# A decoder layer on one core: B and C gated first, a router over both halves of the tokens, new instruction sequences

## What was changed

The gate of B and C has its own count on the semaphore `xbc`; the score matmul waits for this count alone, and the transposes of x wait for the second. The router compares the two token halves in one operation each, with bf16 compare results, and joins three pairs of operations; the softplus of dt joins one pair. The strings of TensorE, ScalarE, VectorE and GpSimd and the bank table are new; SyncE's string is as before.

```diff
--- before.py
+++ after.py
@@ -78,27 +78,27 @@
 
 ORDERS = {
     "PE": (
-        "0000000aaaaaab0000001200101003100222001110000011b01111bc3b11330111011011222000022222120122101022"
-        "2120c1b2c0bc0212330032d12212121333332131031001310133231cc33100332023d211301332132000000d20d03221"
-        "2223020dd002220021000131321030210320233000020110200100101013113023323222231122113311311331312313"
-        "2122312211113221123133233321331233212321311332233232323222323233233333333333"
+        "0000000aabaaaa0000010211100320200230303b00b1110c0000101111b1110011101101122210000222222021210122"
+        "2120c1b2c0bc0212330032d12212123132333131031001310133231cc33103032023d31121303213203000002d020d22"
+        "2123020dd002220021000310130213020020120000002001101111230113303232233222313212113311311331311332"
+        "1232121111232122123123323331213311212332133223323323232322233233233333333333"
     ),
     "ACT": (
-        "00112233000000aaaaaab00000000010001200001121100000111b1bbbbc111113311101011122220000222222012220"
-        "012221110ccccc2000002223333d12121222113333331010113330000000000000133311111333322d323122333dddd2"
-        "222122222200000200111111111111100332003002222222222222330300000000000033333333311111113113333333"
-        "3333333112112222122111221112222113332122111333323322332233222223333333333333"
+        "00112233000000aabaaaa0000100100020003203b000bbbb1111c0000011111111101110101112222000022222200122"
+        "212221110ccccc2000002223333d12121222113333331010113330000000000000133311111333322d3231223332dddd"
+        "222212222200000200111111111111100300300232222222222222000000000000033333333333311111113113333333"
+        "3333333111122212211122122112222111111233322332332332233223322223333333333333"
     ),
     "DVE": (
-        "aaabbbcccddd0000000000a12000001103000122000021000011111aa33011000001bb11131111112222220000111112"
-        "2222200022211111122cb0c0022322223333302011113333222220311130333c3300010331133331122220000000d000"
-        "3d33333122222200d2200100111100200200223333220000110001001011101110333222222232223311331111113333"
-        "1133112222111221122313333332213331221332113312233233222332332223333233333333"
+        "aaabbbcccddd000000000012110031000a220330002aa0030010000111110b00000b1111111111111222222111100002"
+        "2222000222211111122cb000c22322223333302011112222233330311130333c33100033011333311222230000000333"
+        "33d000d222122200d2200100001111000022220000020000112011111011133330223332222232223311331111113333"
+        "1133112211122122122313322333311333122112331223323323322233233223333233333333"
     ),
     "POOL": (
-        "aaabbbcccddd00000000000000a1111111122222222000000333333330000000aa1111110110000000000000bbb11111"
-        "12222221111122222211111111111111c2cc200002222233333323322222222222220333300303000000000000000000"
-        "000333331111d3dd33333333333331222211111111111111111111111120000000000000002222222222222222222222"
+        "aaabbbcccddd0000000000000011111111222222220033333333a0000aa00000001111110b0000000000000bb1111111"
+        "11111122222222222211111111111111c220000cc2222233333322222222222222330333303030033333000000000000"
+        "00000000111133333333333333ddd1222211111111111111111111111100000000000000022222222222222222222222"
         "2233333333111111111111111333333333333333333333222222222222222333333333333333"
     ),
     "SP": (
@@ -179,18 +179,18 @@
 BANK_OF = {
-    "ctx": "3 5 5 6", "xk_p": "6 2 1 6", "xk_s": "3 6 6 3", "xv": "4 2 0 0", "l1b": "6 5 6 0", "dta": "6 6 5 5",
+    "ctx": "3 3 6 6", "xk_p": "6 1 1 6", "xk_s": "4 2 6 0", "xv": "5 4 0 2", "l1b": "6 2 4 4", "dta": "6 4 6 0",
...
@@ -358,7 +358,7 @@
         h4 = x1
         hT = xnT
         rt = per_batch("rt", [P, 4, T, NR], n=2)
-        cmp_ = per_batch("cmp", [P, 2, NR * NR], n=1)
+        cmp_ = per_batch("cmp", [P, 2, T * NR * NR], BF16, n=1)
         rsum = per_batch("rsum", [P, 2, T], n=1)
         gates = per_batch("gates", [P, T, NR])
         NG = 3
@@ -549,12 +549,13 @@
             def ssd_a(t, b):
 
                 step, tok, n = f"s{t}a", slice(t * P, (t + 1) * P), T * b + t
-                pe.wait_ge(s["xbc"], b + 1)
+                pe.wait_ge(s["xbc"], 2 * b + 1)
                 claim(WORK_AT, step, b, 0)
                 g = work(step, b, 0)
                 mm(g[:, 0:SEQ - t * P], xbc[b][:, XF, tok], xbc[b][:, XF + 1, t * P:SEQ], start=True, stop=True)\
                     .then_inc(s["g_ps"], 1)
                 claim(WORK_AT, step, b, 1)
+                pe.wait_ge(s["xbc"], 2 * b + 2)
                 for f in range(XF):
                     last = nc.tensor.transpose(work(step, b, 1)[:, f * P:(f + 1) * P], xbc[b][:, f, tok], ident)
                 last.then_inc(s["xtok_ps"], 1)
@@ -1150,13 +1151,14 @@
                 dve.wait_ge(s["dt_exp"], b + 1)
 
                 then(vec.tensor_scalar(S[:, 1, :], S[:, 2, :], 1.0, None, ALU.add))
-                then(vec.tensor_scalar(S[:, 4, :], S[:, 1, :], -1.0, None, ALU.add))
-                then(vec.tensor_tensor(S[:, 4, :], S[:, 2, :], S[:, 4, :], ALU.subtract))
+                then(vec.scalar_tensor_tensor(out=S[:, 4, :], in0=S[:, 1, :], scalar=-1.0, in1=S[:, 2, :], op0=ALU.add,
+                                              op1=ALU.subtract))
                 then(vec.reciprocal(S[:, 1, :], S[:, 1, :]))
                 then(vec.tensor_tensor(S[:, 4, :], S[:, 4, :], S[:, 1, :], ALU.mult))
                 then(vec.scalar_tensor_tensor(out=S[:, 0, :], in0=S[:, 0, :], scalar=0.0, in1=S[:, 3, :],
                                               op0=ALU.max, op1=ALU.add))
-                then(vec.tensor_tensor(dt_t[b][:, :, :].rearrange("p t h -> p (t h)"), S[:, 0, :], S[:, 4, :], ALU.add))
+                then(vec.tensor_tensor(dt_t[b][:, :, :].rearrange("p t h -> p (t h)"), S[:, 0, :], S[:, 4, :],
+                                       ALU.subtract))
                 vec.tensor_tensor(dA[b][:, :, :], dt_t[b][:, :, :],
                                   a_row[:, :].unsqueeze(1).to_broadcast([P, T, NHM]), ALU.mult)\
                     .then_inc(s["dA"], 1)
@@ -1185,7 +1187,7 @@
             def xbc_gate(b):
                 bc = dtx[b][:, :].rearrange("p (f n) -> p f n", f=CF - XF)
                 dve.wait_ge(s["tanh_xbc"], 2 * b + 1)
-                silu(xbc[b][:, XF:CF, :], bc, conv[b][:, XF:CF, :])
+                silu(xbc[b][:, XF:CF, :], bc, conv[b][:, XF:CF, :]).then_inc(s["xbc"], 1)
                 dve.wait_ge(s["tanh_xbc"], 2 * b + 2)
                 silu(xbc[b][:, 0:XF, :], yg[b][:, :, :], conv[b][:, 0:XF, :]).then_inc(s["xbc"], 1)
 
@@ -1418,23 +1420,21 @@
                 then(vec.reciprocal(r[:, 2, :, :], r[:, 0, :, :]))
                 prob = r[:, 2, :, :]
 
-                for t in range(T):
-                    mine = prob[:, t, :].unsqueeze(2).to_broadcast([P, NR, NR])
-                    other = prob[:, t, :].unsqueeze(1).to_broadcast([P, NR, NR])
-                    c = [cmp_[b][:, i, :].rearrange("p (e j) -> p e j", e=NR) for i in range(2)]
-                    then(vec.tensor_tensor(c[0], other, mine, ALU.is_gt))
-                    then(vec.tensor_tensor(c[1], other, mine, ALU.is_equal))
-                    then(vec.tensor_tensor(c[1], c[1], before, ALU.mult))
-                    then(vec.tensor_tensor(c[0], c[0], c[1], ALU.add))
-                    then(vec.tensor_reduce(r[:, 1, t, :], c[0], AX.X, ALU.add))
-                then(vec.tensor_scalar(r[:, 3, :, :], r[:, 1, :, :], 1.5, None, ALU.is_lt))
-                then(vec.tensor_tensor(r[:, 3, :, :], r[:, 3, :, :], prob, ALU.mult))
+                shape = [P, T, NR, NR]
+                mine, other = prob.unsqueeze(3).to_broadcast(shape), prob.unsqueeze(2).to_broadcast(shape)
+                c = [cmp_[b][:, i, :].rearrange("p (t e j) -> p t e j", t=T, e=NR) for i in range(2)]
+                then(vec.tensor_tensor(c[0], other, mine, ALU.is_gt))
+                then(vec.tensor_tensor(c[1], other, mine, ALU.is_equal))
+                then(vec.tensor_tensor(c[1], c[1], before.unsqueeze(1).to_broadcast(shape), ALU.mult))
+                then(vec.tensor_tensor(c[0], c[0], c[1], ALU.add))
+                then(vec.tensor_reduce(r[:, 1, :, :], c[0], AX.X, ALU.add))
+                then(vec.scalar_tensor_tensor(out=r[:, 3, :, :], in0=r[:, 1, :, :], scalar=1.5, in1=prob, op0=ALU.is_lt,
+                                              op1=ALU.mult))
                 then(vec.tensor_reduce(rsum[b][:, 0, :], r[:, 3, :, :], AX.X, ALU.add))
                 then(vec.reciprocal(rsum[b][:, 1, :], rsum[b][:, 0, :]))
-                then(vec.tensor_tensor(gates[b][:, :, :], r[:, 3, :, :],
-                                       rsum[b][:, 1, :].unsqueeze(2).to_broadcast([P, T, NR]), ALU.mult))
-
-                then(vec.tensor_scalar(gates[b][:, :, :], gates[b][:, :, :], 1.0 / 16, None, ALU.mult))
+                then(vec.scalar_tensor_tensor(out=gates[b][:, :, :], in0=r[:, 3, :, :], scalar=1.0 / 16,
```

(4 more changed lines are left out.)

## The program it belongs to

```python
# mixer: in_proj -> z (512), xBC (512 + 128 + 128), dt (8); xBC = silu(causal conv of 4 taps)
dt = softplus(dt + dt_bias); dA = dt * A
Y  = scan of (C B^T) * exp(segment sums of dA) * dt on x,  + x * D
x1 = x + rmsnorm(Y * silu(z)) @ W_out
# cross attention on ctx: rmsnorm of q and k by head, softmax, values
# latent attention: rope, causal softmax
# experts
probs = sigmoid(logits)                       # 7 routed experts
scores, idx = top_k(probs, 2); scores = scores / sum(scores)
out = shared + sum over e of w[e] * expert_e(x),   expert = (silu(x wg) * (x wu) / 8) wd
```

## Baseline

| | before |
|---|---|
| device time, median of three runs | 433.41 us |
| time of the profiled execution | 436.69 us |
| its span | 434.9 us |
| TensorE matmul busy | 382.1 us (88%), 2804 instructions |
| VectorE busy | 283.2 us (65%), 676 instructions |
| ScalarE busy | 204.9 us (47%), 331 instructions |
| GpSimd busy | 120.2 us (28%), 142 instructions |
| mean granted clock of TensorE | 0.967 of full speed |
| chain that ended last: TensorE, VectorE, ScalarE, DMA | 62%, 9%, 9%, 8% |

### Its profile

How to read it: one execution, slowest core, us unless ns; L and a number is a source line. 1 busy time by engine, 2 the same in 40 slices (tenths; PEclk the granted TensorE clock), 3 DMA queues, 4 the chain that set the end, 5 groups by cost and what they waited for, 6 DMA issues and landing times.

```text
span 434.9 us, 7662 instructions
## 1 busy us (share of the span) xinstructions
PE 382.1 (88%) x2804; PEld 274.0 (63%) x2804; DVE 283.2 (65%) x676; ACT 204.9 (47%) x331; POOL 120.2 (28%) x142
## 2 busy tenths in 40 slices
PE   7877966887999899988878888998888998999995
PEld 4655845654667556654436655884556777888884
DVE  2898497638766865576283527976836587375875
ACT  3553339556864668524756557214445413432210
POOL 1872327320515425136031256000016001001000
PEclk9998989899999979996999989999999999999999
DMA  8930007500006400368305476910003800000000
GB/s 282 418 121 0 2 0 145 123 0 2 0 2 140 66 2 27 62 146 168 38 16 120 89 158 97 170 12 24 6 2 81 139 1 5 2 25 2 0 26 25
DMA packets 21173, 29.80 MB, mean 69 GB/s; under 512 B 2768, under 2 KB 18448, under 8 KB 19472
## 3 DMA queue, kind: packets, MB, share of 16 engines
q1 hardware_dynamic: 21136, 29.31, 30.1%
HBM read 21.86 MB, written 7.34 MB: 67 GB/s over the span
## 4 chain that ended last, share of the span: by engine, by line
PE 62%; DVE 9%; ACT 9%; DMA 8%; issue 5%; POOL 3%; SPq 3%; DVEq 0%; ACTq 0%
PE pair L847 8%; PE outs L680 6%; PE pair L863 5%; ACT probs L992 4%; PE pair L524 3%; DMA ctx<-ctx_in 3%; PE last_bank L847 3%; PE pair L564 3%; PE last_bank L630 3%; DVE fmx L1363 2%; PE pair L661 2%; DVE conv L1172 2%; PE pair L598 2%; PE pair L751 2%; DMA stack_fk<-scratch_fk 2%
## 5 line engine op out<-in xcount | busy, mean ns | idle before, releaser
L992 ACT ACTIVATE probs<-pair 128x1024 f32<-128x1024 f32 x64 | 63.5, 1024 | 21.7 <-PE outs L680 10.8
L847 PE MATMUL pair<-rows,w_experts 128*128 128x256 f32 x200 | 47.3, 382 | 0.0
L847 PEld LDWEIGHTS pair<-rows,w_experts 128*128 128x128 f32 x200 | 37.3, 190 | 5.4 <-issue 0.4
L680 PE MATMUL outs<-probs,xvals 128*32 128x256 f32 x512 | 36.9, 408 | 2.0 <-ACT probs L992 2.0
L1464 DVE SCALAR_TENSOR_TENSOR x<-pair,gates,x 128x256 f32<-128x256 f32 x46 | 20.1, 478 | 23.7 <-PE pair L863 23.6
L1012 ACT ACTIVATE probs<-pair 128x768 f32<-128x768 f32 x32 | 25.2, 810 | 21.1 <-PE pair L782 14.6
L524 PE MATMUL pair<-rows,w_w_in 128*128 128x256 f32 x152 | 34.8, 383 | 0.0
L1172 DVE SCALAR_TENSOR_TENSOR conv<-pair,w_mixer,conv 128x255 f32<-128x255 f32 (+2 forms) x72 | 30.7, 474 | 3.9 <-ACT conv L927 3.0
L524 PEld LDWEIGHTS pair<-rows,w_w_in 128*128 128x128 f32 x152 | 28.3, 190 | 4.1 <-issue 0.3
L661 PE MATMUL pair<-stack_xq,stack_xk 48*128 48x256 bf16 x256 | 23.1, 280 | 8.7 <-ACT probs L992 6.0
L1026 ACT ACTIVATE sg<-pair 128x256 f32<-128x256 f32 x25 | 9.6, 383 | 44.1 <-PE pair L847 44.1
(11 more groups left out here) (280 smaller groups left out, 839.6 us busy)
## 6 DMA issues: line engine op xcount, KB each, us to landing
w_experts<-pack_experts SPq DMA_DIRECT2D x1, 3072.0 KB, 14.9
stack_fk<-scratch_fk SPq DMA_DIRECT2D x24, 128.0 KB, 4.2
stack_fq<-scratch_fq SPq DMA_DIRECT2D x24, 128.0 KB, 5.3
scratch_xk<-parts_xk SPq DMA_DIRECT2D x12, 128.0 KB, 5.1
stack_xk<-scratch_xk SPq DMA_DIRECT2D x8, 192.0 KB
scratch_xq<-parts_xq SPq DMA_DIRECT2D x12, 128.0 KB, 2.4
stack_xq<-scratch_xq SPq DMA_DIRECT2D x8, 192.0 KB
scratch_fk<-parts_xk SPq DMA_DIRECT2D x12, 128.0 KB, 2.2
```

What stands on the lines that cost most here:

```text
L680: last = mm(o[32 * j:32 * j + 32, :], xvals[b][:, kt, XC * head:XC * head + 32], probs(f"x{n}", b, j // 2)[:, j % 2, kt * SEQ:(kt + 1) * SEQ],
L847: last = mm(work(f"e{e}", b, 0)[:, g * SEQ:(g + 1) * SEQ], gate_up[:, e, k, g, :], hT[b][:, k, :], start=k == 0, stop=k == KD - 1)
L992: run(probs(f"x{n}", b, i)[:, :, :].rearrange("p a n -> p (a n)"), pair(f"x{n}", b, i)[:, :], ACT.Exp, scale=float(XD) ** -0.5).then_inc(s ...
```

## Expected

TensorE, busy for 382.1 of 434.9 us, was taken to set the end, so only its gaps could be won. The sum was 433.4 - 4 - 0.6 - 0.2 + 1.4 = 430.0 us, range 424.5 to 435.5.

## Measured

Faster: a run takes 1.1% less time than it did.

| | before | after |
|---|---|---|
| device time, median of 20 runs | 437.8 us (433.12 to 443.07) | 432.36 us (428.38 to 435.29) |
| ratio of after to before | | 0.9891, 95% interval 0.9863 to 0.9919 |
| profiled execution, its span | 436.69, 434.9 us | 433.79, 432.0 us |
| TensorE matmul busy, idle in the span | 382.1, 52.8 us | 385.4, 46.6 us |
| VectorE busy, instructions | 283.2 us, 676 | 277.1 us, 644 |

The changed kernel is 1.1% faster. The median before is higher than the 433.41 us given at first because that came from three runs and this one from 20. The ratios in this document leave out runs that the comparison marked as disturbed; medians and means are of all runs.

What follows compares the result with a forecast made beforehand.

Steps and rivals of the forecast that it cites:

- TensorE sets the end and only its gaps can be won: Whole kernel: TensorE is busy 382.1 of 434.9 us; its gaps from 30 to 100 us come to 14.2 us.
- The late load of the third context as the largest part of 4 us: TensorE's 3.60 us wait before the transposes at 75.42 us: an earlier context is the largest gap in 4 us won.
- Filling gaps with the small work of batches 1 to 3: Normalisations and small projections go between the first batch's dependent steps on TensorE; priced within the 4 us of early gain.
- The code at 0.8 us: Score matmul starting ahead of the gate of x gains 0.6 us; router cut from 16 operations to 9 gains 0.2.
- 1.4 us given back later: Later batches: work pulled forward leaves less to fill gaps, a loss of 1.4 us.
- The way to a slower kernel: Fourth cross attention after the first batch's experts: TensorE waits up to 6 us more than won, 436 us; over 1% slower 0.15.

Runs made afterwards that it cites:

- the changed kernel with early contexts: The changed kernel with the contexts of batches 2 and 3 loaded at the start: 433.76 us, 0.9867 of the kernel before.

## Afterwards

### Why the prediction was right, and where it was not

**The main cause.** The gain of 1.1% comes from the new sequences, and in them first of all from the part up to 142 us, the third batch's output projection: with the code and only that early part the kernel took 0.9899 of the time before, with the code alone 0.997, with the code and only the later part 0.9967. In the early part the key path of the second batch's context (batch 1: key projection, head sums, and the split in bf16 parts), which now runs before that batch's scan, carries a share. With this path alone put back to its old place the changed kernel took 438.26 us, as much as the kernel before (438.44). At equal granted clock (one straight line of time against mean clock, 3.6 us for 0.01, fitted through all runs with a level for each kernel) that is 2.2 of the 5.1 us gained; the rest of the loss goes with a lower clock, 0.954 in place of 0.965.

**TensorE sets the end and only its gaps can be won:** borne out. Its idle time fell from 52.8 to 46.6 us in the two traces. They were taken at different clocks, so the fall is only roughly the gain.

**The late load of the third context as the largest part of 4 us:** this is the step that failed. The prediction took the longest wait of TensorE (3.60 us) as the main price. With the contexts of batches 2 and 3 loaded at the start the kernel before took 0.9998 of its time: TensorE got to the scores of batch 1 4.7 us sooner, and VectorE read them 0.6 us sooner, because in its order the key split of batch 1 stood ahead and itself waited for ScalarE and GpSimd. In the changed kernel VectorE has split these keys before the gate of x, so it goes from the gates straight to the scores. The stretch that held the wait (60 to 100 us) idles as long as it did, 7.7 us for 7.8; the fall is in the stretch ahead of it (30 to 60 us), 6.4 to 3.9. The size was too large as well: 4 us was forecast, the two stretches together idle 2.6 us less, and the kernel with the code and only the early sequences lies 2.6 us below the code alone at equal clock (3.2 when only the runs behind the ratios are fitted).

**A second change in the same place, which the prediction does not have.** ScalarE loads a table of functions, 1.28 us each time, on its way between the gates and the key normalisation. In the kernel before it makes 15 loads, three of them between the squares of batch 1's keys and their normalisation, on which VectorE waits; in the changed kernel it makes 9, none of them there. All kernels with 15 loads took 0.9967 to 1.0032 of the time before, all with 9 took 0.9827 to 0.9899. No run changes the loads alone, so VectorE's order and ScalarE's loads are both open as the reason why the place of the keys pays.

**Filling gaps with the small work of batches 1 to 3:** not tested. The transposes of batch 3's first normalisation, pulled ahead alone in the kernel before, gave 1.0032, but at a place where TensorE had no gap. That it put 148 matmuls between 30 and 60 us in place of 134 fits the forecast.

**The code at 0.8 us** (0.6 for the score matmul that no longer waits for the gate of x, 0.2 for the router): not contradicted, and too small to tell from nothing. Alone it gave 0.997, and 0.4 us at equal clock, uncertain by 0.9. How 0.6 us follows from "at most 0.3 us a batch" for four batches the prediction does not say. The score matmul did start during the gate of x (75.60 us; the gate ran from 74.53 to 76.70), and VectorE read the scores only behind its gates, at 77.82. The router's VectorE time fell from 13.2 to 8.2 us for the four batches (before: 9.0 for the halves and six small operations at 0.7 each; after: 5.4 and four at 0.7), 1.25 us a batch where 1.2 was forecast. The router joins two pairs of operations, and with the softplus three are joined in all. The Trainium skill, "VectorE: DVE Perf Modes", section "The TRN2 errata", says that a source in SBUF costs a fixed extra time for every instruction, so that one larger tile pays it once. The trace agrees: 49 elements took 0.21 to 0.29 us and 98 took 0.21 to 0.40, though the joined operations also write bf16, which no run holds apart.

**1.4 us given back later:** not borne out. TensorE idled 3.3 us more between 142 and 230 us, but 5.5 us less from there to the end, and at equal clock the later sequences added 2.1 us of gain to the early ones (uncertain by 1.1) where a loss was forecast.

**The way to a slower kernel,** ScalarE's exponentials of the fourth cross attention coming too late by up to 6 us, a price for which no row was given: it did not happen. TensorE's waits for the exponentials of the cross attention (scores and values together, all four batches) fell from 8.0 to 2.6 us. The lists of waits of TensorE (us in total, times, longest), before:

```profile
PE pair L661 <- ACT probs L992: 6.0, 11, 1.0
...
PE outs L680 <- ACT probs L992: 2.0, 3, 1.2
```

After:

```profile
PE pair L752 <- DMA stack_fk<-scratch_fk: 3.1, 1, 3.1
...
PE pair L662 <- ACT probs L993: 1.9, 4, 0.6
...
PE outs L681 <- ACT probs L993: 0.7, 2, 0.5
```

The new wait of 3.1 us for the keys of the latent attention, at 210 us, is about as long as what the middle gave back.

**The number.** 430.0 us was forecast and 432.36 measured, inside the range of 424.5 to 435.5. The forecast started from 433.41 us of three runs; against the 437.8 us of 20 runs the kernel gained 5.4 us where 3.4 were expected. So the forecast came near in part by luck: its start was 4.4 us too low, its early gain too large, and the later part, forecast as a loss, was a gain.

What stays open: what of the place of the keys pays, VectorE's order or ScalarE's fewer table loads; which other steps of the early part carry the rest; why the later sequences added nothing without the early ones.

### What to carry to other kernels

The longest wait of the busiest engine is not its price: before a wait is priced, look at when the next engine in the chain, in its own order, would take the result. A found instruction order can be taken apart on the chip: cut all engines' orders where both have done the same steps, and join the halves; then put single steps back. A step that is moved alone can meet an accumulator bank that is still held, and can change how often ScalarE loads its tables; look for both in the trace before the time is read as the price of the move. A step moved to test whether it fills a gap has to land in one. In a kernel whose engine clock moves from run to run, give the granted clock beside every time and compare at equal clock.

### What the runs showed of the hardware

The granted clock of TensorE goes with much of the spread between runs of one kernel: the changed kernel had spans from 426.6 to 433.5 us at mean clocks from 0.957 to 0.976, by and large the longer at the lower clocks. A stretch at the lower level (1.2 GHz) and one at the full level (2.4 GHz) in the changed kernel, by windows:

```profile
67.40:74.20 6.80, 6.65 (x28) 5.48 (x29) 5.67 (x8) 3.99 (x7) 5.56 (x5) 0.50 0.14 40
24.70:28.40 3.70, 3.70 (x20) 3.21 (x18) 2.65 (x8) 3.52 (x5) 2.44 (x5) 1.00 0.02 4
```

The first stretch begins with the end of TensorE's wait of 1.53 us for the decays of batch 1, and three waits of 0.61 to 0.69 us stand in the 8 us ahead of that. The same sixteen matmuls of a projection, in its timeline, at the full level and then from within that stretch to 1.6 us behind its end:

```profile
24.73 3.72 PE L524 MATMUL pair<-rows,w_w_in 128*128 128x256 f32 x16
...
69.96 5.81 PE L524 MATMUL pair<-rows,w_w_in 128*128 128x256 f32 x16
```

So the stretch cost these matmuls 2.1 us. If it came from the waits ahead of it, which no run here holds apart, a gap can cost more than its own length, and another order of the steps can have another mean clock: on one chip it was 0.963 for the changed kernel with early contexts and 0.954 for the changed kernel with the keys put back. By the fitted slope, 0.01 of mean clock (of a span of 430 us some 8.6 us at half rate) goes with 3.6 us, an estimate of 0.42 us for each us at half rate (0.35 by the line through the ratios' runs). The Trainium skill, "TensorE: Matmul & The Clock Gate", section "Terms", puts the cost at the slowed time multiplied by one less the granted share, which is 0.5 at half rate. The runs come out somewhat lower.

A table load of ScalarE took 1.28 us each time, 15 times in the kernel before and 9 times in the changed one.
